# Four chained graph layers on eight cores: heads of the attention paired and grouped in TensorE's tiles, the label weights applied before the aggregation, and a new order of all steps

## Chip, cores and metric

The kernel runs on the 8 cores of one Trainium2 chip. Each core works alone on 4 of the 32 graphs; nothing is exchanged. The metric is the device time of the slowest core in microseconds (us), as the median of several runs.

## What is computed

Each graph has 256 nodes with 256 features (x) and a 256 x 256 integer matrix adj of zeros and ones with a full diagonal. Four layers follow one another; LN is a layer norm with gain and shift.

```python
# layer 0: 8 heads of 32 features, then a gelu MLP
n = LN(x); q, k, v = n @ wq + bq, n @ wk + bk, n @ wv + bv
p = softmax(q @ k.T / sqrt(32) + where(adj > 0, 0.1 * adj * adj, -inf))   # per head
x = x + (p @ v) @ wo + bo;   x = x + gelu(LN(x) @ w1 + b1) @ w2 + b2
# layer 1: 8 heads, no MLP
x = LN(x + softmax(where(adj == 0, -inf, q @ k.T / sqrt(32))) @ v @ Wo + bo)
# layer 2: one head of 256 features
x = LN(x + softmax(where(adj == 0, -inf, (x @ Wq) @ (x @ Wk).T / 16)) @ (x @ Wv) @ Wo + bo)
# layer 3: mean over neighbours for each label 1..4, then a gated update
agg = concat_d( (adj == d) / (rowsum(adj == d) + 1e-8) @ x );   out = relu(agg @ Wd.T + bd)
r, z = sigmoid(out @ Wri.T + x @ Wrh.T + ..), sigmoid(out @ Wzi.T + x @ Wzh.T + ..)
n = tanh(out @ Wni.T + bni + r * (x @ Wnh.T + bnh));   x = LN((1 - z) * n + z * x)
```

## The kernel before

A core holds two graphs at a time (s = 0 and 1), and does two such rounds. All dense products are kept at full precision by halves: a value is split into a rounded high half and the rest as a low half (names ending in h and l, or WH and WL for weights), and a product is three matmuls, high with high, high with low, low with high (`products`, L1262 to 1273, and `mm3`, L1255 to 1260, for the scores).

The order of the work is written out by hand: `STEPS` is a list of some 620 steps such as `("score", 0, 1, 5)`. Each engine walks the list (`walk`) and issues its own part of each step, so the list sets the order on all five engines at once; semaphores count finished steps. An engine takes its instructions strictly in the order of the list, so a step that waits holds up all that stands behind it on that engine.

One attention head is this chain. `score` on TensorE writes q k' of one head (2 blocks of 128 rows, 3 matmuls each, which use 32 of the 128 rows of the array) into PSUM bank 0 or 1, by the head's number. `score` on VectorE (L1081) adds the mask and the bias and finds the row's extreme while it moves the bank to `S` in SBUF, one instruction per block. `score` on ScalarE (L810) takes the exponential in place and sums the rows. `turn_p` on TensorE (L1440) transposes the result in 4 pieces into bank 2, and `turn_p` on ScalarE (L780) copies that to `PT`. `pv` (L1459) multiplies two heads' `PT` with `V` into bank 3, 32 columns of the array for each head. After 8 heads `heads` (L1100) divides by the row sums, and `proj` applies the output weights. TensorE's `score` of head h waits for VectorE's evictions of head h-2.

```python
            if h >= 2:                                   # TensorE, score
                wait(score_max, "score", 2, 4)
            ins = e.matmul(halved(3)[p:p + HD, c, :], V[:, s, k, one * HD:one * HD + HD], PT[:, one % 2, k, :],
```

Between the heads of one graph stand the steps of the other graph: its MLP (`up`, `down`), or its layers 2 and 3. Layer 2 makes its weighted rows in `z2` (L1551), divides them on VectorE (L1167), and transposes them (`turn(s, "z2")`). Layer 3 builds one mask per label (`masks`), counts neighbours by matmuls with a vector of ones (`count`, L1578), spreads the reciprocal counts over partitions by copies and transposes (`count_low`, `spread`, L1587), multiplies each mask with the node features (`agg`, L1606), scales (L1205), splits in halves (GpSimd L670, VectorE L1123) and applies the label weights (`wd`).

At the start the gain of the first norm is multiplied into q0, k0, v0 and that of the second into w1; the shifts are multiplied through the raw weights by matmuls with one column (`fold_first`, L1327, and `fold_w1`, L1348). GpSimd prepares mask and bias of each graph (`prep_bias`, `prep_mask`, L628 to 642), splits the later weights (`split`, L599 to 605) and makes the high halves (`high`, L670).

Of the kernel before, what the change touches and what calls it, by code (L numbers as in the profile page):

```python
# [12 lines left out]
F32R = mybir.dt.float32r  # L13
# [16 lines left out]
SLOTS = 3  # L30
# [25 lines left out]
for _n in DRAM:  # L56
# [4 lines left out]
COLS = ["ln1_g", "ln1_b", "ln2_g", "ln2_b", "bq0", "bk0", "bv0", "bq1", "bk1", "bv1",  # L61
# [5 lines left out]
ROWV = ["bo0", "b2", "bo1", "bo2", "g1", "be1", "g2", "be2", "g3", "be3"]  # L67
# [3 lines left out]
BAT = {"q0": 0, "k0": 2, "v0": 4, "q1": 6, "r": 8, "z": 10, "nh": 12, "b1": 14}  # L71
# [7 lines left out]
    ("gains",), ("warm", 22), ("load_x", 0, 0), ("first", "q0"), ("load_cols",), ("stats", 0, "in"), ("load_adj", 0, 0),  # L79
    ("load_first",), ("load_x", 1, 0), ("load_second",), ("load_adj", 1, 0), ("load_ring",), ("norm", 0, "in"),  # L80
    ("turn", 0, "in"), ("first_low", "q0"), ("first", "k0"), ("first", "v0"), ("turn_low", 0, "in"), ("first_low", "k0"),
    ("prep_copy", 0), ("prep_bias", 0), ("prep_mask", 0), ("fold_first",), ("qk", 0, 0), ("first_low", "v0"),
    ("qk_low", 0, 0), ("second",), ("stats", 1, "in"), ("v", 0, 0), ("norm", 1, "in"), ("residual", 0, "in"),
    ("score", 0, 0, 0), ("residual", 1, "in"), ("fold_w1",), ("turn_p", 0, 0, 0), ("prep_copy", 1), ("split", "w1", 0),
    ("score", 0, 0, 1), ("split", "w1", 1), ("score", 0, 0, 2), ("turn_p", 0, 0, 1), ("prep_bias", 1), ("score", 0, 0, 3),
    ("turn", 1, "in"), ("score", 0, 0, 4), ("split", "w1", 2), ("turn_low", 1, "in"), ("qk", 1, 0), ("v", 1, 0),
    ("prep_mask", 1), ("pv", 0, 0, 0), ("split", "w1", 3), ("pv", 0, 0, 1), ("qk_low", 1, 0), ("pv", 0, 0, 2),
    ("turn_p", 0, 0, 2), ("split", "w2", 0), ("split", "w2", 1), ("turn_p", 0, 0, 3), ("score", 0, 0, 5),
    ("score", 0, 0, 6), ("turn_p", 0, 0, 4), ("pv", 0, 0, 3), ("score", 0, 0, 7), ("turn_p", 0, 0, 5), ("split", "w2", 2),
    ("pv", 0, 0, 4), ("pv", 0, 0, 5), ("pv", 0, 0, 6), ("turn_p", 0, 0, 6), ("turn_p", 0, 0, 7), ("recip", 0, 0),  # L90
    ("pv", 0, 0, 7), ("split", "w2", 3), ("recip_turn", 0, 0), ("heads", 0, 0), ("heads_low", 0, 0), ("score", 1, 0, 0),
    ("score", 1, 0, 1), ("score", 1, 0, 2), ("proj", 0, "o0"), ("turn_p", 1, 0, 0), ("split", "q1", 0), ("split", "k1", 0),
    ("turn_p", 1, 0, 1), ("stats", 0, "mid"), ("pv", 1, 0, 0), ("score", 1, 0, 3), ("pv", 1, 0, 1), ("turn_p", 1, 0, 2),
    ("norm", 0, "mid"), ("score", 1, 0, 4), ("turn", 0, "norm"), ("residual", 0, "mid"), ("turn_low", 0, "norm"),
    ("split", "v1", 0), ("keeps", 0), ("split", "o1", 0), ("turn_p", 1, 0, 3), ("score", 1, 0, 5), ("pv", 1, 0, 2),
    ("pv", 1, 0, 3), ("turn_p", 1, 0, 4), ("up", 0, 0), ("up_low", 0, 0), ("turn_p", 1, 0, 5), ("up", 0, 1),
    ("up_low", 0, 1), ("score", 1, 0, 6), ("up", 0, 2), ("down", 0, 0), ("up", 0, 3), ("up_low", 0, 2), ("down", 0, 1),
    ("score", 1, 0, 7), ("up_low", 0, 3), ("down", 0, 2), ("down", 0, 3), ("fold_o1",), ("mlp_sum", 0), ("pv", 1, 0, 4),
    ("turn", 0, "sum"), ("pv", 1, 0, 5), ("pv", 1, 0, 6), ("turn_p", 1, 0, 6), ("turn_low", 0, "sum"), ("turn_p", 1, 0, 7),
    ("pv", 1, 0, 7), ("residual", 0, "x2"), ("qk", 0, 1), ("recip", 1, 0), ("qk_low", 0, 1), ("v", 0, 1),  # L100
    ("recip_turn", 1, 0), ("heads", 1, 0), ("fold2", 0), ("heads_low", 1, 0), ("proj", 1, "o0"), ("score", 0, 1, 0),
    ("stats", 1, "mid"), ("fold2", 1), ("score", 0, 1, 1), ("turn_p", 0, 1, 0), ("split", "wd", 0), ("score", 0, 1, 2),
    ("turn_p", 0, 1, 1), ("pv", 0, 1, 0), ("score", 0, 1, 3), ("norm", 1, "mid"), ("score", 0, 1, 4), ("pv", 0, 1, 1),
    ("turn_p", 0, 1, 2), ("turn", 1, "norm"), ("pv", 0, 1, 2), ("score", 0, 1, 5), ("turn_p", 0, 1, 3),
    ("turn_low", 1, "norm"), ("split", "wd", 1), ("split", "wd", 2), ("keeps", 1), ("pv", 0, 1, 3), ("turn_p", 0, 1, 4),
    ("score", 0, 1, 6), ("up", 1, 0), ("residual", 1, "mid"), ("up_low", 1, 0), ("turn_p", 0, 1, 5), ("up", 1, 1),
    ("pv", 0, 1, 4), ("up", 1, 2), ("up_low", 1, 1), ("down", 1, 0), ("up", 1, 3), ("split", "wd", 3), ("up_low", 1, 2),
    ("up_low", 1, 3), ("down", 1, 1), ("score", 0, 1, 7), ("down", 1, 2), ("down", 1, 3), ("mlp_sum", 1),
    ("turn", 1, "sum"), ("pv", 0, 1, 5), ("turn_p", 0, 1, 6), ("turn_p", 0, 1, 7), ("recip", 0, 1), ("split", "rh", 0),
    ("turn_low", 1, "sum"), ("pv", 0, 1, 6), ("pv", 0, 1, 7), ("qk", 1, 1), ("qk_low", 1, 1), ("residual", 1, "x2"),  # L110
# [1599 lines left out]
```

## Time and profile before

| what | value |
|---|---|
| median of 3 runs, slowest core | 473.07 us (472.38 to 477.28) |
| span of the profiled execution, slowest core (core 0) | 471.1 us |
| spans of the 8 cores | 461.4 to 471.1 us |
| TensorE busy, instructions | 413.0 us (88%), 2822 |
| VectorE busy | 240.4 us (51%) |
| ScalarE busy | 210.3 us (45%) |
| GpSimd busy | 165.7 us (35%) |

The span runs from the first to the last instruction of the slowest core; the measured time is that of the whole execution. Matmuls are pipelined, so the busy time of one line overlaps that of the next, and the time that a matmul takes from the stream is read from the distance between starts. In the profile's names `bank` is PSUM, `S` the scores and probabilities, `PT` the transposed ones, `WH`/`WL` the halves of the weights, `tTh`/`tTl` the halves of a transposed activation, `hf`, `hh`, `hl` a hidden activation and its halves, `nb` mask and bias. Some groups of the trace have the suffix x with the number of instructions.

### The profile page before, as it was taken

To read this page: it belongs to the slowest core of one execution; us is meant where nothing else is said; L and a number is where in the kernel's file an instruction comes from. 1 tells how busy PE (TensorE), PEld (TensorE's weight loads), DVE (VectorE), ACT (ScalarE), POOL (GpSimd) and SP (SyncE) were. 2 spreads that over 40 slices of the span, in tenths; PEclk is the share of its full clock that TensorE was granted. 3 is DMA by queue.
4 is the path that set the end of the run, shared out by engine and by line. 5 is a ranking of instruction groups with operands and counts; after the bars stand their busy time and mean duration, and the time that the engine had idled before them with its cause. 6 is when DMAs were issued, how large, how long until landed. Compare 5 with 4: busy or idle time off the path is not lost.

```text
span 471.1 us, 7620 instructions; the slowest of 8 cores (461.4 to 471.1 us)
## 1 busy us (share of the span) xinstructions
PE 413.0 (88%) x2822; PEld 348.6 (74%) x2822; DVE 240.4 (51%) x689; ACT 210.3 (45%) x535; POOL 165.7 (35%) x196
## 2 busy tenths in 40 slices
PE   5998779978888889799998899898999897789991
PEld 5987466957677757689776798596688766689991
DVE  3642244235424364555776646633633465877464
ACT  2334544824554454304663136584574664231221
POOL 5299823210517076323426325221112010213632
PEclk8756965999779978789998999799699899999996
DMA  7600310001301020000000000000000000000000
GB/s 213 213 1 2 90 45 24 0 24 46 112 1 46 24 59 10 0 24 1 23 24 10 14 1 1 24 2 1 1 1 0 1 1 2 1 0 1 2 22 22
DMA packets 7620, 12.82 MB, mean 27 GB/s; under 512 B 800, under 2 KB 3872, under 8 KB 7456
## 3 DMA queue, kind: packets, MB, share of 16 engines
q1 hardware_dynamic: 7584, 12.34, 8.8%
q8 instruction: 22, 0.36, 0.3%
q14 instruction: 14, 0.11, 0.1%
HBM read 11.29 MB, written 1.05 MB: 26 GB/s over the span
## 4 chain that ended last, share of the span: by engine, by line
PE 51%; DVE 9%; ACT 8%; issue 4%; POOL 3%; POOLq 0%; DVEq 0%
PE bank L1265 9%; PE bank L1272 8%; PE bank L1267 8%; PE bank L1459 5%; PE bank L1440 5%; PE bank L1258 3%; ACT S L810 3%; PE bank L1606 3%; ACT PT L780 2%; PE bank L1259 2%; PE bank L1260 2%; PE bank L1394 2%; DVE S L1081 2%; PE bank L1578 1%; PE bank L1551 1%
## 5 line engine op out<-in xcount | busy, mean ns | idle before, releaser
L810 ACT ACTIVATE S<-S,nmax 128x256 f32<-128x256 f32 x128 | 63.8, 499 | 53.9 <-DVE nmax L1081 53.8
L1081 DVE CUSTOM_DVE_ANT_0 S<-bank,nb 128x256 f32<-128x256 f32 x128 | 48.3, 420 | 40.3 <-PE bank L1260 40.1
L611 POOL TENSOR_TENSOR rstd<-rstd,power 128x2 f32<-128x2 f32 x20 | 15.1, 753 | 144.3 <-DVE rstd L1026 144.3
L780 ACT ACTIVATE PT<-bank 128x512 f32<-128x512 f32 x66 | 38.9, 590 | 45.4 <-PE bank L1440 37.7
L1440 PE MATMUL bank<-ident,S 128*128 128x128 f32 x256 | 50.2, 327 | 10.1 <-ACT PT L780 7.7
L1440 PEld LDWEIGHTS bank<-ident,S 128*128 128x128 f32 x256 | 33.6, 164 | 27.1 <-issue 12.0
L670 POOL TENSOR_SCALAR hh<-hf 128x512 fp32r<-128x512 f32 x31 | 20.9, 676 | 91.2 <-ACT hf L830 56.4
L1459 PE MATMUL bank<-PT,V 128*32 128x256 f32 x256 | 40.7, 447 | 10.3 <-ACT PT L780 9.6
L1265 PE MATMUL bank<-tTh,WH 128*128 128x256 f32 x176 | 49.7, 311 | 0.1
L1123 DVE TENSOR_TENSOR hl<-hf,hh 128x512 fp32r<-128x512 f32 x31 | 26.3, 850 | 45.0 <-POOL hh L670 45.0
L1267 PE MATMUL bank<-tTh,WL 128*128 128x256 f32 x176 | 47.3, 298 | 0.0
L1258 PE MATMUL bank<-kh,qh 32*128 32x256 f32 x128 | 43.0, 366 | 3.4 <-ACT nx L780 1.9
L1265 PEld LDWEIGHTS bank<-tTh,WH 128*128 128x128 f32 x176 | 36.7, 209 | 2.8 <-issue 2.2
L1267 PEld LDWEIGHTS bank<-tTh,WL 128*128 128x128 f32 x176 | 36.6, 208 | 0.0
L1259 PE MATMUL bank<-kl,qh 32*128 32x256 f32 x128 | 35.9, 308 | 0.0
L1260 PE MATMUL bank<-kh,ql 32*128 32x256 f32 x128 | 35.8, 307 | 0.0
L1258 PEld LDWEIGHTS bank<-kh,qh 32*128 32x128 f32 x128 | 24.4, 210 | 15.0 <-issue 9.6
L1459 PEld LDWEIGHTS bank<-PT,V 128*32 128x32 f32 x256 | 13.5, 121 | 25.2 <-ACT PT L780 11.9
L1272 PE MATMUL bank<-tTl,WH 128*128 128x256 f32 x176 | 29.7, 293 | 0.0
L1272 PEld LDWEIGHTS bank<-tTl,WH 128*128 128x128 f32 x176 | 25.7, 202 | 0.0
L1259 PEld LDWEIGHTS bank<-kl,qh 32*128 32x128 f32 x128 | 25.3, 217 | 0.0
L1260 PEld LDWEIGHTS bank<-kh,ql 32*128 32x128 f32 x128 | 25.3, 217 | 0.0
(256 smaller groups left out, 983.5 us busy)
## 6 DMA issues: line engine op xcount, KB each, us to landing
rc<-weights SPq DMA_DIRECT2D x22, 256.0 KB, 2.7
rowv<-rows SPq DMA_DIRECT2D x1, 1280.0 KB, 10.9
xin<-x SPq DMA_DIRECT2D x4, 256.0 KB, 2.9
adjb<-adj SPq DMA_DIRECT2D x4, 256.0 KB, 3.9
out<-res_y SPq DMA_DIRECT2D x4, 256.0 KB, 2.1
S<-weights SPq DMA_DIRECT2D x3, 256.0 KB, 5.5
hf<-weights SPq DMA_DIRECT2D x1, 512.0 KB, 11.5
res_y<-weights SPq DMA_DIRECT2D x1, 512.0 KB, 12.9
```

Of the source, the lines that this page charges most:

```text
L780: e.activation(dst, src, ACT.Copy).then_inc(done, 1)
L810: e.activation(S[:, h % SLOTS, r, :], S[:, h % SLOTS, r, :], ACT.Exp, bias=nmax[:, h % SLOTS, r:r + 1], scale=-1.0, accum_out=rsum[:, r, h ...
L1081: e.tensor_tensor_reduce(S[:, h % SLOTS, r, :], halved(h % 2)[:, r, :], nbias[s][a][:, r, :], 1.0, 3.3e38, ALU.add, ALU.min, nmax[:, h % S ...
L1123: tt(half_lo(t)[:, slot, :], half_f(t)[:, slot, :], f32(half_hi(t)[:, slot, :]), ALU.subtract).then_inc(done, 1)
L1258: e.matmul(dst, lh, rh, start=first, stop=False, skip_group_check=shared)
L1259: e.matmul(dst, lh, rl, start=False, stop=False, skip_group_check=shared)
L1260: return e.matmul(dst, ll, rh, start=False, stop=last, skip_group_check=shared)
L1265: e.matmul(dst, lh, rh, start=first and n == 0, stop=False, skip_group_check=True)
L1267: e.matmul(dst, *other, start=False, stop=False, skip_group_check=True)
L1272: ins = e.matmul(dst, *low, start=False, stop=last and n == len(terms) - 1, skip_group_check=True)
L1440: ins = e.transpose(halved(2)[:, k, r * P:r * P + P], S[:, h % SLOTS, r, k * P:k * P + P], ident[:, :])
L1459: ins = e.matmul(halved(3)[p:p + HD, c, :], V[:, s, k, one * HD:one * HD + HD], PT[:, one % 2, k, :], start=k == 0, stop=k == DC - 1)
```

## The change

The reference and the number formats stay. Nine things differ:

1. `pair` takes the place of TensorE's `score`: it issues the 12 matmuls of two heads (2i and 2i+1) in turn, so that neighbours in the stream use different 32-row strips of the array and different banks (0 and 1). It waits until VectorE has emptied both banks of the pair before.
2. `pv` runs once for 4 heads instead of once for 2, and takes the four in turn; `PT` has 4 buffers instead of 2, `S` has 4 instead of 3.
3. `count` moves from TensorE to VectorE: 8 comparisons with a row sum for each graph, each waiting for the one before; the reciprocals stay on the rows, so that `spread` and `count_low` go.
4. Layer 3 applies the label weights first: `wd` on the node features, `wd_low` splits the result from PSUM, `agg` multiplies with the mask, VectorE scales rows and adds up in `y`, and a new `turn_out` transposes the sum.
5. `z2` is computed transposed: `turn(s, "z2")` goes, ScalarE and VectorE split it from PSUM, and the division moves into the eviction of `proj(s, "vo2")`.
6. Gains and shifts of the first layer's two norms are applied to the rows (`centre` and `norm`), so that `fold_first`, `fold_w1` and the scaling of q0, k0, v0 and w1 by gains go; the gains come in by a DMA of their own, `load_ln`.
7. Two of the mask's steps go from GpSimd to VectorE (`prep_edge`, `prep_zero`).
8. SyncE's queue: `load_ln`, both x, then adj and weights, with the weights' ring ahead of v0, o0, the rows and w1.
9. `STEPS` is a new list of 605 steps. Table loads of ScalarE fall from 12 to 10 in the loop of the heads and the MLP.

```diff
-SLOTS = 3
+SLOTS = 4
 STEPS = [
-    ("gains",), ("warm", 22), ("load_x", 0, 0), ("first", "q0"), ("load_cols",), ("stats", 0, "in"), ("load_adj", 0, 0),
+    ("load_ln",), ("load_x", 0, 0), ("gains",), ("load_cols",), ("stats", 0, "in"), ("load_x", 1, 0),
...
-            def score(s, a, h):
+            def pair(s, a, i):
+                if i == 0:
                     wait(qk_lo, "qk_low", 4)
-                if h >= 2:
-                    wait(score_max, "score", 2, 4)
+                if t.recent("score"):
+                    wait(score_max, "score", 2)
...
                 for r in range(RT):
-                    ins = mm3(halved(h % 2)[:, r, :], ...)
+                    for n, (left, right) in enumerate(((qh, kh), (qh, kl), (ql, kh))):
+                        for one in (2 * i, 2 * i + 1):
+                            p = one % HPC * HD
+                            ins = e.matmul(halved(one % 2)[:, r, :], left[p:p + HD, s, c, r * P:r * P + P], right[p:p + HD, s, c, :],
+                                           start=n == 0, stop=n == 2)
                 ins.then_inc(score_mm, 1)
...
             def pv(s, a, h):
-                if h % 2 == 0:
-                    return
                 after(turn_p_ok, ("turn_p", s, a, h))
                 for k in range(DC):
-                    for one in (h - 1, h):
-                        c, p = one // HPC, one % HPC * HD
+                    for j in range(HPC):
+                        p, one = j * HD, c * HPC + j
...
-            def count(s):
-                wait(mask_ok, "masks", LABELS)
...
+            def count(s):                       # VectorE
+                for l in range(LABELS):
+                    for r in range(RT):
+                        if (l, r) != (0, 0):
+                            wait(cnt_ok, "count", LABELS * RT, LABELS * RT - l * RT - r)
+                        tsc(marks[:, :], adjf[s][:, r, :], float(l + 1), 0.0, ALU.is_equal, ALU.add,
+                            accum_out=rcnt[s][:, l * RT + r:l * RT + r + 1]).then_inc(cnt_ok, 1)
...
+            def wd_low(s, d):
+                tt(half_lo(t)[:, d % 2, :], bank[:, bk(t, 6 + d % 2), :], f32(half_hi(t)[:, d % 2, :]), ALU.subtract)
...
             def agg(s, d):                      # VectorE
-                tt(half_f(t)[:, d % 2, :]..., halved(bk(t, 6 + d % 2)), counts(t)[:, d, :]..., ALU.mult)
+                for r in range(RT):
+                    if d == 0:
+                        tsc(total, part, rate, None, ALU.mult).then_inc(agg_ok, 1)
+                    else:
+                        stt(total, part, rate, total, ALU.mult, ALU.add).then_inc(agg_ok, 1)
```

On TensorE, in the middle of the first attention block (graph 0, layer 0), before: one score (kh, kl with qh, ql), transposes of probabilities (ident, S) and the products with V.

```order
L1258 MATMUL bank<-kh,qh 128x256
L1259 MATMUL bank<-kl,qh 128x256
L1260 MATMUL bank<-kh,ql 128x256
L1258 MATMUL bank<-kh,qh 128x256
L1259 MATMUL bank<-kl,qh 128x256
L1260 MATMUL bank<-kh,ql 128x256
L1440 MATMUL bank<-ident,S 128x128 x4
L1459 MATMUL bank<-PT,V 32x256 x4
L1440 MATMUL bank<-ident,S 128x128 x8
L1459 MATMUL bank<-PT,V 32x256 x4
```

The same place on TensorE in the changed kernel:

```order
L1396 MATMUL bank<-ident,S 128x128 x4
L1383 MATMUL bank<-kh,qh 128x256 x2
L1383 MATMUL bank<-kl,qh 128x256 x2
L1383 MATMUL bank<-kh,ql 128x256 x2
L1383 MATMUL bank<-kh,qh 128x256 x2
L1383 MATMUL bank<-kl,qh 128x256 x2
L1383 MATMUL bank<-kh,ql 128x256 x2
L1413 MATMUL bank<-PT,V 32x256 x8
L1396 MATMUL bank<-ident,S 128x128 x4
```

Each kind of score matmul now comes twice in a row, once for each head of the pair, and V's products stand in groups of 8 for four heads.

On VectorE, in the second attention block (graph 1, layer 0), between two heads' evictions (ISA S,nmax), before: the low half of a transposed norm (tTl), the mask's minimum (keep) and the low halves of the MLP (hl).

```order
L1081 ISA S,nmax<-bank,nb 128x256
L1081 ISA nmax 128x1
L1060 TENSOR_TENSOR tTl<-bank,tTh 128x512
L1001 TENSOR_REDUCE keep<-nb 128x2
L1004 TENSOR_SCALAR keep<-keep 128x2
L1081 ISA S,nmax<-bank,nb 128x256
L1081 ISA nmax 128x1
L1081 ISA S,nmax<-bank,nb 128x256
L1081 ISA nmax 128x1
L1123 TENSOR_TENSOR hl<-hf,hh 128x512 x2
```

The same place on VectorE in the changed kernel, where marks and rcnt are the comparison and the counts of the neighbours:

```order
L1052 ISA S,nmax<-bank,nb 128x256
L1052 ISA nmax 128x1
L1031 TENSOR_TENSOR tTl<-bank,tTh 128x512
L1165 TENSOR_SCALAR marks,rcnt<-adjb 128x256 x8
L1169 TENSOR_SCALAR rcnt<-rcnt 128x8
L1172 RECIPROCAL rcnt<-rcnt 128x8
L1101 TENSOR_TENSOR hl<-hf,hh 128x512 x3
L1052 ISA S,nmax<-bank,nb 128x256
L1052 ISA nmax 128x1
```

The count of graph 1, ten instructions, now stands in one piece between the evictions of two pairs.

## Rows read from the trace of the kernel before

**Rows 1.** The page's head and busy times, and the core's clock.

```profile
span 471.1 us, 7620 instructions; the slowest of 8 cores (461.4 to 471.1 us)
PE 413.0 (88%) x2822; PEld 348.6 (74%) x2822; DVE 240.4 (51%) x689; ACT 210.3 (45%) x535; POOL 165.7 (35%) x196
core 0: 471.1 us, clock 0.882
```

**Rows 2.** Busy time of each engine in two stretches, with clock and DMA.

```profile
core 0: us, PE busy (x) PEld busy (x) DVE busy (x) ACT busy (x) POOL busy (x), PEclk, DMA share, GB/s
0.00:60.00 60.00, 48.63 (x280) 41.35 (x281) 23.50 (x81) 23.55 (x62) 42.07 (x51) 0.77 0.34 102
60.00:161.00 101.00, 89.31 (x557) 72.26 (x557) 39.23 (x119) 50.69 (x124) 29.11 (x35) 0.83 0.13 37
```

**Rows 3.** TensorE's timeline, one score alone: first, last, next step.

```profile
22.08 0.38 PE L1258 MATMUL bank<-kh,qh 32*128 32x256 f32 x1
...
22.99 0.38 PE L1348 MATMUL bank<-colv,hf 128*128 128x1 f32 x2
```

**Rows 4.** TensorE's timeline, two scores in a row (12 matmuls).

```profile
59.80 0.35 PE L1258 MATMUL bank<-kh,qh 32*128 32x256 f32 x1 [0.78 <-ACT nx L780]
...
60.12 0.39 PE L1258 MATMUL bank<-kh,qh 32*128 32x256 f32 x2
60.34 0.28 PE L1259 MATMUL bank<-kl,qh 32*128 32x256 f32 x2
...
60.82 0.28 PE L1260 MATMUL bank<-kh,ql 32*128 32x256 f32 x1
```

**Rows 5.** TensorE's timeline: products with V at two clocks, and z2's full-width ones.

```profile
154.68 1.06 PE L1459 MATMUL bank<-PT,V 128*32 128x256 f32 x8 [0.69 <-ACT PT L780]
131.02 1.79 PE L1459 MATMUL bank<-PT,V 128*32 128x256 f32 x8 [1.72 <-ACT PT L780]
400.05 1.89 PE L1551 MATMUL bank<-nx,hf 128*128 128x256 f32 x8
```

**Rows 6.** TensorE's timeline: a count's first rows and its successor, and the folds.

```profile
396.75 0.58 PE L1578 MATMUL bank<-ones_r,qh 128*128 128x2 f32 x4
398.54 0.36 PE L1265 MATMUL bank<-WH 128*128 128x256 f32 x1
10.26 5.28 PE L1327 MATMUL bank<-colv,S 128*128 128x1 f32 x24 [1.97 <-DMA S<-weights]
27.68 1.09 PE L1440 MATMUL bank<-ident,S 128*128 128x128 f32 x4
```

**Rows 7.** Groups by line: a head's work on ScalarE and VectorE; spread's transposes.

```profile
L810 ACT ACTIVATE S<-S,nmax 128x256 f32<-128x256 f32 x128 | 63.8, 499 | 53.9 <-DVE nmax L1081 53.8
L1081 DVE CUSTOM_DVE_ANT_0 S<-bank,nb 128x256 f32<-128x256 f32 x128 | 48.3, 420 | 40.3 <-PE bank L1260 40.1
L780 ACT ACTIVATE PT<-bank 128x512 f32<-128x512 f32 x66 | 38.9, 590 | 45.4 <-PE bank L1440 37.7 <-PE bank L1459 7.2
L810 ACT ACTIVATION_READ_ACCUMULATOR S<-S,nmax 128x1 f32 x128 | 23.9, 187 | 0.0
L1587 PE MATMUL bank<-ident,V 128*128 128x128 f32 x16 | 2.9, 313 | 2.0 <-DVE V L1194 2.0
```

**Rows 8.** Groups by line: VectorE's and GpSimd's instructions that go, come or move.

```profile
L1123 DVE TENSOR_TENSOR hl<-hf,hh 128x512 fp32r<-128x512 f32 x31 | 26.3, 850 | 45.0 <-POOL hh L670 45.0
L1060 DVE TENSOR_TENSOR tTl<-bank,tTh 128x512 fp32r<-128x512 f32 x21 | 14.5, 689 | 20.4 <-ACT tTh L780 20.4
L1039 DVE SCALAR_TENSOR_TENSOR nx<-res_y,mv,rowv 128x256 f32<-128x256 f32 x16 | 7.0, 478 | 0.0
L1081 DVE DVE_READ_ACCUMULATOR2_ANT nmax<- 128x1 f32 x128 | 10.6, 83 | 0.1
L629 POOL TENSOR_SCALAR nb<-adjb 128x512 f32<-128x512 f32 x4 | 7.7, 1932 | 0.3
L670 POOL TENSOR_SCALAR hh<-hf 128x512 fp32r<-128x512 f32 x31 | 20.9, 676 | 91.2 <-ACT hf L830 56.4 <-DVE hf L1205 25.9 <-ACT hf L876 4.8
```

More of the change, by code:

```diff
@@ new lines @@
+    ("wd", 1, 3), ("prep_bias", 1), ("wd_low", 1, 3), ("score", 0, 0, 6), ("agg", 1, 2), ("agg", 1, 3),
+    ("residual", 0, "in"), ("gates_hid", 1, "zn"), ("turn_out", 1), ("norm", 0, "fin"), ("count", 1), ("store", 0),
+    ("gates_hid", 1, "r"), ("relu", 1), ("turn", 1, "in"), ("relu_low", 1), ("turn_low", 1, "in"), ("turn_p", 0, 0, 6),
+    ("gates_out", 1), ("gates", 1), ("cand", 1), ("qk", 1, 0), ("turn_p", 0, 0, 7), ("recip_turn", 0, 0),
+    ("prep_mask", 1), ("recip", 0, 0), ("qk_low", 1, 0), ("pv", 0, 0, 7), ("pair", 1, 0, 0), ("heads", 0, 0),
@@ L180 @@
 ]
-LATE = ["turn_adj", "a2", "score2", "masks", "turn_p2", "count", "count_low", "z2", "spread", "hidden", "agg", "agg_low", "wd",
+LATE = ["turn_adj", "a2", "score2", "masks", "turn_p2", "z2", "z2_low", "wd", "wd_low", "agg", "turn_out",
         "relu", "relu_low", "gates_hid", "gates_out", "gates", "cand", "turn_back"]
 def in_late(step):
-    return step[0] in LATE or (step[0] in ("turn", "turn_low") and step[2] in ("l1", "z2", "l2")) or (
+    return step[0] in LATE or (step[0] in ("turn", "turn_low") and step[2] in ("l1", "l2")) or (
@@ L541, in load_adj @@
                     wait(adjT_mm, "turn_adj", alone=True)
+                    wait(rc_ok, "count", alone=True)
                 e.dma_start(adjb[:, s, :, :], adj_v[2 * ahead + s]).then_inc(adj_in[s], 16)
@@ L550, in load_x @@
                     wait(res_ok, "residual", alone=True)
-                    wait(spread_mm, "spread", alone=True)
                 e.dma_start(xin[:, s, :, :], x_v[2 * ahead + s]).then_inc(x_in[s], 16)
@@ L1077, in score @@
                     masked()
-                wait(score_mm, "score", alone=True)
+                after(score_mm, ("pair", s, a, h // 2))
                 for r in range(RT):
@@ new lines, in agg @@
+                for n, (half, ready_half, step) in enumerate(((half_hi(t), wd_hi, "wd"), (half_lo(t), wd_lo, "wd_low"))):
+                    after(ready_half, (step, s, d))
+                    for r in range(RT):
+                        for k in range(DC):
+                            ins = e.matmul(halved(bk(t, 4 + d % 2))[:, r, :], masks_of(t, s)[d][:, k, r * P:r * P + P], half[:, d % 2, k * D:k * D + D],
+                                           start=(n, r, k) == (0, 0, 0), stop=(n, r, k) == (1, RT - 1, DC - 1), skip_group_check=True)
@@ L1623, in gates_hid, with turn_out @@
+                ins.then_inc(agg_mm, 1)
+            def turn_out(s):
+                after(agg_ok, ("agg", s, LABELS - 1), 2)
+                for r in range(RT):
+                    for c in range(DC):
+                        ins = e.transpose(halved(bk(t, 4))[:, c, r * P:r * P + P], y[:, s, r, c * P:c * P + P], ident[:, :])
+                ins.then_inc(out_turned, 1)
             def gates_hid(s, which):
```

539 lines of the change are left out of this document (230 added, 309 removed), and 5 rows, old and new, of the table STEPS.

## Prediction

> **What bounds the kernel now.** I read the head of the profile's page first, then the clock of the core, the busy times by stretch, TensorE's timeline at a few places, and last the groups by line. TensorE is busy for 413.0 of 471.1 us; VectorE stands at 51%, ScalarE at 45%, GpSimd at 35% [rows 1]. So TensorE's stream is the path nearly everywhere, and the idle rest is 58 us. The first 60 us are the exception: TensorE is busy for 48.6 of them while GpSimd is at 42.1 of 60, and the granted clock is 0.77, against 0.83 in the next 101 us and 0.882 over the whole core [rows 1, 2]. A mean of 0.882 between the levels 1.2 and 2.4 GHz means the lower one for 23.6% of the time. The same 8 products with V take 1.06 us at the upper level and 1.79 us at the lower, a factor of 1.69 [rows 5], so a saving that I read at the upper level is worth 1 / (0.764 + 0.236 / 1.69) = 1.11 times as much over the kernel.
>
> The profiled execution is the sum's base: its span of 471.1 us lies 2.0 us under the median of the runs (473.07), and I add these 2.0 us at the end.
>
> **Scores in pairs.** A score alone holds TensorE from 22.08 to 22.99, 0.91 us for 6 matmuls [rows 3]. Where two scores follow each other, the 12 matmuls start between 59.80 and 60.82; the rows marked x2 show two matmuls inside 0.28 us, the time that a single one has in the last row [rows 4]. Those are the second half of one head and the first half of the next, which lie in different 32-row strips and in different banks. So strips do run side by side in this kernel; three of the 12 slots are saved already. With 0.2 us to the next step such a couple costs 1.22 us. Before, 40 scores stand alone and 12 couples follow each other: 40 x 0.91 + 12 x 1.22 = 51.0 us. After, all 12 matmuls of a pair alternate between strips, which makes 6 slots, the price of one score: 32 x 0.91 = 29.1 us. The difference of 21.9 us is 24 us with the clock's factor. If strips did not overlap at all in the new order it would be nothing.
>
> **Products with V in fours.** Eight of them, two heads side by side, take 1.06 us; eight matmuls of the full width (z2) take 1.89 us [rows 5], so two column strips side by side are nearly free. Four side by side are not in the trace. The bounds are 1.06 us for a group of 16 (free again; saves 17.0 us) and 2 x 1.06 (nothing saved). I take 1.15, near the lower end as two strips show: 16 x (2.12 - 1.15) = 15.5 us, with the factor 17 us.
>
> **Work that leaves TensorE.** A count holds it from 396.75 to 398.54, 1.79 us [rows 6]; four make 7 us. The 32 transposes of `spread` are busy for twice 2.9 us [rows 7]; without their overlap with neighbours I take 5. The first fold takes 5.28 us, the second lasts from 22.99 to 27.68, 4.7 us [rows 3, 6]. Behind the first, the projection waits in any case for low halves of weights that VectorE makes meanwhile, so of the 10 us I count 5.5. `turn_out` puts back the 16 transposes that z2 loses: zero. Together TensorE's path shrinks by 24 + 17 + 7 + 5 + 5.5 = 58.5 us, to 412.6.
>
> **What comes back.** VectorE loses 16 low halves at 0.850, 16 scalings, 8 spreads and 4 splits at about 0.69, and 8 divisions at 0.48: 37 us. It gains 16 low halves from PSUM at 0.689, 32 scalings and 16 centrings at 0.478, 8 mask steps that I put at 0.5 (GpSimd's 1.932 is no measure of them), and 32 comparisons with a row sum [rows 8]. Such a comparison is not in the trace; the bounds are 0.42 (the eviction's instruction alone) and 0.85 (that and a full wait for it), and I take eviction with accumulator, 0.420 + 0.083 = 0.50 [rows 7, 8], as the instruction has the same two parts. So 11.0 + 15.3 + 7.6 + 4 + 16 = 54 us, 17 more than before. At 257 of some 415 us VectorE is not the bound, but a count is one block of 4.3 us, and evictions, and behind them the next pair, queue up behind it. The first lies where VectorE waits for the rows of the DMA anyway; for the other three I count half, 6.5 us. (Wholly covered: 0; uncovered with the upper price: 20.)
>
> A pair waits until all four evictions of the pair before are done, (48.3 + 10.6) / 128 x 4 = 1.84 us [rows 7, 8], where a score waited for those of two heads back. In the new list a pair follows one of the same block at 24 places. Three have less TensorE work between than that (none, two groups of transposes, one projection); I add 3 us for all.
>
> GpSimd loses 20 high halves at 0.676, 8 mask steps at 1.93 and the scaling of w1 [rows 8], 32 us of 166. In most stretches it was idle and this is worth nothing, but some 10 us of it lie in the first 60 us, where it prepares the masks and weights that the first heads and the first MLP wait for. TensorE is idle for 11.4 us there [rows 2]; I count 7 us back. The ring's and the rows' DMAs change places, and VectorE's first eviction stands behind the arrival of the rows as it did before: zero.
>
> The sum: 412.6 + 6.5 + 3 - 7 = 415 us of span, 417 us measured.
>
> **Rivals.** *ScalarE and VectorE take over inside the heads.* A head costs ScalarE 2 x (0.499 + 0.187) + 0.590 = 1.96 us, a block of eight 15.7 us [rows 7], and the copies of q, k, v and norms bring it to about 19. After the change TensorE's own work in the five blocks with the least MLP work between the pairs is about 14 us: 4 x 0.91 + 2 x 1.15 + 8 x 0.65 for transposes (1.09 at the lower clock [rows 6], by 1.69), and some 3 of other steps. Then ScalarE ends last there, 5 us each: 25 us, 442 measured. For it speaks that ScalarE's copies of PT already wait 45 us, in a chain; against it that the work of the other graph still follows each block. The Trainium skill says the same as a rule: in "TensorEngine Tiling (Array Packing)", section "PSUM Bottleneck", tiling speeds up TensorE but not the emptying of PSUM, which may become the bottleneck. No row before the change decides it.
>
> *The idle time shrinks too.* Of the 58 us a good part is waiting behind scores and folds that go; if a third of it goes, 397 us.
>
> *The clock falls.* TensorE with less to do may be granted the lower level more often. If its share doubled to 47%, the factor would be 1.24 instead of 1.11, 12% more on about 320 us of stream: 38 us, 455. For it: the lowest clock is in the stretch with the most idle time [rows 2]. Against it: the idle share of the forecast is not larger than before's first 161 us.
>
> *The tiles do not overlap in the new order* (a change that doesn't do what it says): without the 24 us of the scores, 441. Rows 4 speak against it.
>
> *Slower: VectorE's queue holds every pair.* TensorE stands still at each pair until VectorE, in order, has come through what is queued before the four evictions. If this leaves 2.1 us bare at each of 32 pairs, it costs 67 us in place of the 3 above: 412.6 + 67 + 6.5 - 7 + 2 = 481. It decides from 1.8 us a pair, where it eats the 58.5 us. Against it: 21 of the 24 places have cover on TensorE.
>
> **How the numbers follow.** Forecast 417 (its own range 402 to 432): 0.46. ScalarE and VectorE: 0.22. Idle time shrinks: 0.13. Clock: 0.06. No overlap: 0.04. Slower: 0.06. Within 1%, a mixture that just cancels: 0.03. About 1% is what a measurement of this kernel can tell from no change. The range of 388 to 452 holds the first three cases and the one without overlap, and leaves out the clock, the slower case, no change and a tail. Faster: 0.46 + 0.22 + 0.13 + 0.06 + 0.04 = 0.91.
>
> **What would show it.** In the changed kernel's trace a pair of scores should take 0.9 us at the upper clock, with two starts in each slot; a group of 16 products with V 1.1 us; TensorE's busy time should be about 350 us; a comparison 0.5 us; the first block's division (`heads`) should come some 17 us earlier (5.5 + 7, and an eighth of the 41 us of pairs and fours). The forecast is wrong if ScalarE's exponentials no longer wait for VectorE inside the blocks and TensorE is idle for over 80 us, if the mean clock is under 0.8, or if waits of the pairs for VectorE exceed 20 us.

## The result, and the profile after

The changed kernel takes 378.38 us in the median (4 runs, 377.5 to 379.99), the kernel before 474.66 (4 runs). The ratio is 0.803, with a 95% interval of 0.799 to 0.807. The forecast was 417 us with a range of 388 to 452, so the sign was right and the gain, 96 us in place of 56, was larger than the range allowed. In some executions the cores of one die show a lower clock and run longer; the medians here are of all executions, the ratios leave those out.

The page's head and the core of the profile, to be read against [rows 1]:

```profile
span 375.3 us, 7345 instructions; the slowest of 8 cores (370.9 to 375.3 us)
PE 323.9 (86%) x2670; PEld 285.2 (76%) x2670; DVE 253.9 (68%) x768; ACT 208.2 (55%) x538; POOL 137.1 (37%) x164
core 0: 375.3 us, clock 0.962
```

The terms of the prediction's sum make 354.5 us of work for TensorE (413.0 less 58.5; "about 350" in its list of signs) and 60.6 us of idle time (58.1, plus 6.5 and 3, less 7). Measured are 323.9 and 51.4. These two differences, 31 and 9 us, are the whole miss of 40 us of span. Most of the first one is the clock: 354.5 us was reckoned with the old factor of 1.11. Core 0 now has 0.962, which is the lower level for 7.6% of the time, a factor of 1 / (0.924 + 0.076 / 1.69) = 1.03, and 354.5 x 1.03 / 1.11 is 329, an estimate. So some 25 us are the clock and 5 us the size of the work: TensorE's work was sized well, and its clock was not.

Busy times of the two stretches of [rows 2] (first core, same columns), where the clock was 0.77 and 0.83 and is now 0.94 and 0.97 (the third number from the end):

```profile
0.00:60.00 60.00, 44.64 (x359) 37.81 (x360) 42.24 (x152) 35.07 (x94) 36.61 (x48) 0.94 0.38 115
60.00:161.00 101.00, 90.69 (x739) 78.67 (x738) 67.71 (x199) 56.94 (x147) 43.98 (x50) 0.97 0.16 46
```

In the same 60 us TensorE now issues 359 matmuls in place of 280, and VectorE is busy for 42 us in place of 23.5. The first block's division (`heads`) begins at 44.2 us; it was at 59.7. That is 15.5 us earlier (forecast: 17). Its line before and after, with the first and the last start:

```profile
L1100 DVE TENSOR_TENSOR nx<-bank,nx x8: 681/692/693, 59.7 to 396.8; 128x512 f32<-128x512 f32 x8
```

```profile
L1071 DVE TENSOR_TENSOR nx<-bank,nx x8: 678/692/692, 44.2 to 308.8; 128x512 f32<-128x512 f32 x8
```

TensorE's timeline, a group of products with V and a pair of scores, against [rows 3 to 5]:

```profile
42.99 1.07 PE L1413 MATMUL bank<-PT,V 128*32 128x256 f32 x16 [0.69 <-ACT PT L754]
43.99 0.38 PE L1383 MATMUL bank<-kh,qh 32*128 32x256 f32 x2
...
44.69 0.28 PE L1383 MATMUL bank<-kh,ql 32*128 32x256 f32 x2
44.90 0.66 PE L1396 MATMUL bank<-ident,S 128*128 128x128 f32 x4
```

Sixteen products take 1.07 us (8 took 1.06), and a pair lasts from 43.99 to 44.90, 0.91 us, what one score took. Both as forecast. (A product with V is one matmul of the program and two instructions in the trace, so the 8 of the order above are 16 here.)

Groups by line, against [rows 7, 8]:

```profile
L784 ACT ACTIVATE S<-S,nmax 128x256 f32<-128x256 f32 x128 | 63.6, 499 | 13.3 <-DVE nmax L1052 12.9
L1052 DVE CUSTOM_DVE_ANT_0 S<-bank,nb 128x256 f32<-128x256 f32 x128 | 47.6, 418 | 11.7 <-PE bank L1383 11.3 <-POOL nb L634 0.3
L754 ACT ACTIVATE PT<-bank 128x512 f32<-128x512 f32 x64 | 37.8, 590 | 21.9 <-PE bank L1396 15.9 <-PE bank L1413 5.8
L1101 DVE TENSOR_TENSOR hl<-hf,hh 128x512 fp32r<-128x512 f32 x19 | 15.1, 802 | 23.8 <-POOL hh L662 23.7
L1165 DVE TENSOR_SCALAR_CACHE_REDUCE marks<-adjb 128x256 f32<-128x256 f32 x32 | 13.4, 418 | 1.0
```

The heads' instructions last as long as before; their waits shrank, the exponentials' from 53.9 to 13.3 us, the evictions' from 40.3 to 11.7, the copies' from 45.4 to 21.9. A comparison of a count takes 0.42 us and 0.08 for its accumulator (forecast 0.50).

What TensorE waited for (us in total, times, longest), the kernel before, then the changed one:

```profile
PE bank L1459 <- ACT PT L780: 9.6, 10, 1.7
PE bank L1440 <- ACT PT L780: 7.7, 12, 1.0
...
PE bank L1258 <- DVE nmax L1081: 1.4, 1, 1.4
```

```profile
PE bank L1348 <- DVE nx L1024: 16.1, 9, 9.4
PE bank L1396 <- ACT PT L754: 6.5, 9, 1.7
...
PE bank L1383 <- DVE nmax L1052: 3.6, 3, 1.7
...
PE bank L1413 <- ACT PT L754: 1.4, 3, 0.7
```

Products with V (L1459, now L1413) waited 9.6 us for copies on ScalarE and now wait 1.4. The prediction had counted no waits there. Pairs wait 3.6 us for evictions, 2.2 more than scores did (forecast 3). Of the 16.1 us for norms, 9.4 are the kernel's start.

### The profile page after: what moved, and what is told of

Same layout as the page of the kernel before. It is cut to its first block and busy times, and to the rows that moved or that the text cites. A ratio compares the mean times of both kernels' runs of the same rounds, so it can differ in the third digit from the quotient of the medians.

```text
span 375.3 us, 7345 instructions; the slowest of 8 cores (370.9 to 375.3 us)
## 1 busy us (share of the span) xinstructions
PE 323.9 (86%) x2670; PEld 285.2 (76%) x2670; DVE 253.9 (68%) x768; ACT 208.2 (55%) x538; POOL 137.1 (37%) x164
## 5 line engine op out<-in xcount | busy, mean ns | idle before, releaser
L784 ACT ACTIVATE S<-S,nmax 128x256 f32<-128x256 f32 x128 | 63.6, 499 | 13.3 <-DVE nmax L1052 12.9
L1052 DVE CUSTOM_DVE_ANT_0 S<-bank,nb 128x256 f32<-128x256 f32 x128 | 47.6, 418 | 11.7 <-PE bank L1383 11.3
L754 ACT ACTIVATE PT<-bank 128x512 f32<-128x512 f32 x64 | 37.8, 590 | 21.9 <-PE bank L1396 15.9
L1396 PE MATMUL bank<-ident,S 128*128 128x128 f32 x256 | 42.7, 288 | 7.5 <-ACT PT L754 6.5
L1246 PE MATMUL bank<-WH,tTh 128*128 128x256 f32 x120 | 32.5, 302 | 1.8 <-ACT tTh L754 1.8
L1101 DVE TENSOR_TENSOR hl<-hf,hh 128x512 fp32r<-128x512 f32 x19 | 15.1, 802 | 23.8 <-POOL hh L662 23.7
L1248 PE MATMUL bank<-WL,tTh 128*128 128x256 f32 x120 | 30.7, 288 | 0.0
L662 POOL TENSOR_SCALAR hh<-hf 128x512 fp32r<-128x512 f32 x19 | 11.8, 623 | 49.5 <-ACT hf L804 19.9
L1348 PE MATMUL bank<-ident,nx 128*128 128x128 f32 x64 | 14.4, 336 | 16.4 <-DVE nx L1024 16.1
L1383 PE MATMUL bank<-kh,qh 32*128 32x256 f32 x128 | 21.9, 339 | 5.9 <-DVE nmax L1052 3.6
L1246 PEld LDWEIGHTS bank<-WH,tTh 128*128 128x128 f32 x120 | 23.4, 195 | 3.8 <-ACT tTh L754 1.6
L599 POOL TENSOR_TENSOR WL<-rc,WH 128x512 fp32r<-128x512 f32 x18 | 24.2, 1343 | 1.5
L784 ACT ACTIVATION_READ_ACCUMULATOR S<-S,nmax 128x1 f32 x128 | 24.1, 189 | 0.0
```

What stands on the lines that cost most here:

```text
L599: e.tensor_tensor(lo, part, f32(hi), ALU.subtract).then_inc(split_lo, 1)
L754: e.activation(dst, src, ACT.Copy).then_inc(done, 1)
L784: e.activation(S[:, h % SLOTS, r, :], S[:, h % SLOTS, r, :], ACT.Exp, bias=nmax[:, h % SLOTS, r:r + 1], scale=-1.0, accum_out=rsum[:, r, h ...
L1052: e.tensor_tensor_reduce(S[:, h % SLOTS, r, :], halved(h % 2)[:, r, :], nbias[s][a][:, r, :], 1.0, 3.3e38, ALU.add, ALU.min, nmax[:, h % S ...
L1101: tt(half_lo(t)[:, slot, :], half_f(t)[:, slot, :], f32(half_hi(t)[:, slot, :]), ALU.subtract).then_inc(done, 1)
L1246: e.matmul(dst, lh, rh, start=first and n == 0, stop=False, skip_group_check=True)
```

## Experiments

All runs beside the kernel before on the same chip. "Against changed" is (ratio - 0.8029) x 474.66 us; the intervals make it good to some 2 to 4 us. count_one, heads_less and old_thin leave work out, so their results are not those of the reference.

```
run            median us   ratio (95%)              against changed
pairs_apart    392.59      0.830 (0.825 to 0.835)     +13
fours_apart    378.77      0.802 (0.798 to 0.806)       0
both_apart     392.69      0.833 (0.828 to 0.837)     +14
twos_late      392.29      0.829 (0.823 to 0.836)     +13
twos_early     409.23      0.865 (0.861 to 0.869)     +29
heads_old      426.02      0.891 (0.884 to 0.898)     +42
old_stream     447.93      0.949 (0.943 to 0.954)     +69
all_old        455.91      0.967 (0.960 to 0.973)     +78
count_twice    395.94      0.836 (0.827 to 0.845)     +16
count_one      378.48      0.802 (0.798 to 0.806)       0
count_spread   386.10      0.815 (0.811 to 0.819)      +6
masks_pool     381.44      0.804 (0.795 to 0.812)       0
heads_less     384.59      0.814 (0.805 to 0.823)      +5
old_pairs      475.39      1.003 (0.998 to 1.007)   (kernel before: +1)
old_thin       476.74      1.000 (0.995 to 1.006)   (kernel before:  0)
old_pv_late    474.53      0.999 (0.994 to 1.004)   (kernel before:  0)
singles        405.15 and 413.68, 399 to 436, no interval
```

### The overlap taken away: pairs_apart, fours_apart, both_apart

```diff
-                for r in range(RT):
-                    for n, (left, right) in enumerate(((qh, kh), (qh, kl), (ql, kh))):
-                        for one in (2 * i, 2 * i + 1):
+                for one in (2 * i, 2 * i + 1):
+                    for r in range(RT):
+                        for n, (left, right) in enumerate(((qh, kh), (qh, kl), (ql, kh))):
...
-                for k in range(DC):
-                    for j in range(HPC):
+                for k, j in [(k, j) for two in ((0, 1), (2, 3)) for k in range(DC) for j in two]:
```

> The changed kernel with its two scores of a pair issued one after the other (six matmuls of one head, then six of the next) in place of alternating; everything else as changed. What strips still overlap is what two scores in a row showed before: 12 matmuls from 59.80 to 60.82, 1.02 us of starts, against 0.71 us in a pair (20.41 to 21.11). So 32 x 0.31 = 10 us more stream. Theory 1 (the granted clock follows how much of TensorE's time goes to narrow matmuls that run alone): clock 0.93 instead of 0.96, and some 12 us on top of the 10, about 400 us. Theory 2 (the clock follows the idle gaps of TensorE, which this leaves alone): clock 0.96, 388 us. Theory 3 (pairs are not what the time hangs on, other engines end last): under 382 us.

> The changed kernel with the 16 products with V of four heads issued as two groups of two heads, as before, in place of four column strips side by side. A group of 16 takes 1.07 us, a group of 8 took 1.06: 16 times up to 1.05 us, 11 to 17 us more stream with some overlap left at the seam. Theory 1 (clock follows narrow work that runs alone): clock 0.93, about 405 us. Theory 2 (clock follows idle gaps): clock 0.96, 390 to 395 us. Theory 3 (other engines end last): under 384 us.

> Both of these at once: the new order and everything else of the change, without the new overlap of strips. Stream 21 to 27 us longer. Theory 1: the clock falls most of the way back to 0.88, to about 0.90, and the time is 420 to 430 us. Theory 2: clock 0.95 or more, 400 to 405 us. Theory 3: under 390 us. If the time is the sum of the two single runs' differences, the two parts are independent.

pairs_apart cost 13 us: theory 2's 10 us and little more. Its clock, 0.945 and 0.951 on the two dies, lies between the 0.93 of theory 1 and the 0.96 of theory 2, so neither theory of the clock is confirmed. TensorE's timeline of it, where x1 and x2 tell how many matmuls a slot holds:

```profile
44.25 0.38 PE L1383 MATMUL bank<-kh,qh 32*128 32x256 f32 x1
...
44.60 0.39 PE L1383 MATMUL bank<-kh,qh 32*128 32x256 f32 x2
```

fours_apart cost nothing, but not for theory 3's reason. Its timeline:

```profile
37.01 1.09 PE L1413 MATMUL bank<-PT,V 128*32 128x256 f32 x16 [0.17 <-ACT PT L754]
```

The two groups of 8, issued one behind the other, still took 1.09 us together: the edit undid nothing. The Trainium skill says in "TensorEngine Tiling (Array Packing)", section "Key Properties", that different tiles can execute in parallel; the trace agrees with 1.09 us, and shows that neighbours in the queue do so without being interleaved. both_apart is pairs_apart once more, so all three of its forecasts missed. An undo of the fours has to put other work between.

### TensorE's old work put back: twos_late, twos_early, heads_old, old_stream, all_old, singles

A step `pv2` for the two heads turned first is set into the list, just ahead of the fourth head's transposes (twos_late) or right behind the second's (twos_early):

```diff
+            def pv2(s, a, h0, h1):
...
+                for h in (h0, h1):
+                    e.wait_ge(turn_p_ok, t.total_at[("turn_p", s, a, h)])
+                pv_some(s, a, (h0, h1))
```

> The changed kernel with each group of 16 products with V cut in two, as other work of TensorE stands between the halves: the first two turned heads of a group just before the transposes of the fourth, the other two where all four stood. (The run fours_apart left them next to each other, and its 16 still took 1.09 us.) Price by the stream: 16 more groups of 8 at 1.06 us, less what they share now, 16 x 1.05 = 17 us; no new wait, as the copies that the first half needs are older than those the fourth transposes need. Theory A (TensorE's stream is the path): 393 to 396 us. Theory B (ScalarE's copies end last there, so TensorE has the time): under 384 us.

> The same, but the first two heads' products right behind the transposes of the second of them, as the old list often had it. TensorE then stands for the copy of these transposes on ScalarE, 0.69 us a time (11.8 us of waits ahead of products with V before, 1.7 us now). Theory A: 17 us of stream and up to 11 us of waits, 395 to 407 us, 3 us or more above twos_late. Theory B (the wait is only moved, and the later transposes wait less for it): as twos_late.

twos_late +13, just under the 393 us of theory A and far from theory B. twos_early +29, just above the 407 us of theory A; that is 17 more than twos_late, all of it waiting. TensorE's waits of twos_late, then of twos_early; the line is that of the products with V:

```profile
PE bank L1405 <- ACT PT L755: 1.1, 2, 0.8
```

```profile
PE bank L1405 <- ACT PT L755: 20.9, 20, 3.9
```

So in the new order the fours are worth 13 us by overlap, and 17 against products that stand right behind the transposes. The kernel before did not wait so long there: 9.6 us, of which 1.4 are left. So some 8 us of idle time went with the move, and twos_early puts back 11 us of waits that were not there before. Theory B fell.

heads_old is twos_early with the edit of pairs_apart; old_stream adds the narrow work:

```diff
+            def columns(n):
+                for _ in range(n):
+                    e.matmul(bank[:, 3, 0:1], ident[:, :], ident[:, 0:1], start=True, stop=True)
...
+                for _ in range(16):
+                    e.matmul(bank[:, bk(t, 4), 0:CW], WH[:, WAT["o0"], 0:P], WH[:, WAT["o0"], 0:CW], start=True, stop=True)
+                for _ in range(8):
+                    e.transpose(bank[:, bk(t, 4), 0:P], ident[:, :], ident[:, :])
```

> twos_early and pairs_apart together: the heads' products as TensorE did them before, in the new order. If the parts add up: 14 us of pairs_apart and what twos_early costs, 410 to 420 us at a clock of 0.94. If the clock follows narrow work that runs alone, more than the sum: clock 0.91, 425 us or more.

> heads_old, and TensorE's other old work put back as idle copies whose results nobody reads: 28 one-column products at the start (as the two folds had), and 16 two-column products and 8 transposes ahead of each z2 (as the counts and spreads had). TensorE then does nearly all that it did before, in the new order, with VectorE, ScalarE and GpSimd as changed. Theory S (the whole gain is TensorE's work, and the clock follows it): 455 to 475 us, clock 0.90 or lower. Theory O (the new order and the other engines' part count by themselves): the parts alone, 415 + 9 + 7 + 4 = 430 to 440 us, clock 0.93 or more, and the rest up to 474 is the order's.

heads_old +42 is the sum of its parts (13 + 29), a little above the 420 us expected, as twos_early was; its clock is 0.954 and 0.946 on the two dies, not the 0.91 of narrow work that costs more than the sum. old_stream adds 27. It fits neither theory: above O's 440, below S's 455. Its dies and those of the kernel before and the changed one (span and clock):

```profile
die 0 (median of its cores): 442.6 us, clock 0.925
die 1 (median of its cores): 440.9 us, clock 0.932
```

```profile
die 0 (median of its cores): 467.1 us, clock 0.901
die 1 (median of its cores): 462.6 us, clock 0.912
```

```profile
die 0 (median of its cores): 373.4 us, clock 0.965
die 1 (median of its cores): 373.7 us, clock 0.965
```

With the work put back, about two thirds of the clock's rise are gone.

singles moves the second head of a pair one step of TensorE later at 25 pairs; all_old is old_stream with that:

```diff
-                for r in range(RT):
...
+                scores(s, a, 2 * i + t.first(s, a, i))
+            def one(s, a, i):
+                scores(s, a, 2 * i + 1 - t.first(s, a, i))
```

> The changed kernel with the second head of each pair issued one step of TensorE later than the first, at the 25 of 32 pairs whose second eviction stands behind that step (7 pairs stay as two heads in a row). This takes the overlap at the seam away too, which pairs_apart left. A score alone is 0.91 us: 25 x 0.91 + 7 x 0.31 = 25 us more stream. If this is the real price of the pairs: 400 to 408 us at a clock of 0.93 to 0.95. If the 14 us of pairs_apart are all that there is in them: 390 to 396 us.

> The run singles once more. The price of the pairs with the seams: 24 us by the prediction, 400 to 405 us; if it is the 14 us of pairs_apart alone, 390 to 395 us.

> old_stream and singles together: TensorE does all that it did before, with hardly any overlap at the seams left, in the new order and with the other engines as changed. By adding up: 448 + 6 to 13 = 454 to 461 us. What lacks to 475 is what the new order and the moved work of VectorE and GpSimd are worth by themselves, 14 to 21 us. If it reaches 470 us or more, nothing is left for them.

singles was too scattered to be priced (399 to 436 us in its two helpings); in its first trace the dies' medians are 391.1 and 391.6 us, against 386.4 and 385.5 in pairs_apart, a hint of some 5 us for the seams. It stays open whether they are worth more than the 9 us between old_stream and all_old. all_old is at 0.967 (0.960 to 0.973): with nearly all of TensorE's old work the new kernel is still 13 to 19 us faster, about the 14 to 21 expected. In the traces (mean of the cores) TensorE is then busy for 395 us where it was 405, at a clock of 0.925 in place of 0.905, and idle for 54 where it was 60.

### The old order: old_pairs, old_thin, old_pv_late

old_pairs issues pairs at even heads in the kernel before:

```diff
-                if h >= 2:
-                    wait(score_max, "score", 2, 4)
+                if h % 2:
+                    return
+                if h >= 2:
+                    wait(score_max, "score", 2, 2)
...
+                        for one in (h, h + 1):
```

> The kernel before, in its old order, with one edit: at an even head TensorE issues the scores of that head and the next, alternating between their strips, and at the odd head none. The stream gets 21.9 us shorter by the count of the prediction. Constant clock, as the prediction took it: 0.88, 451 us. Theory 1 (narrow work): clock 0.91 or more, 440 us or less. Theory 2 (gaps; the old order's gaps stay, and a pair now waits for all evictions before it): clock 0.88 or lower, 451 to 460 us.

It gained nothing (460 us at the most were expected, 475 measured). The page's busy line and TensorE's waits of this run:

```profile
PE 392.9 (83%) x2822; PEld 329.2 (70%) x2822; DVE 242.6 (52%) x689; ACT 209.9 (45%) x535; POOL 166.4 (35%) x196
```

```profile
PE bank L1463 <- ACT PT L780: 12.3, 12, 2.0
PE bank L1431 <- DVE nmax L1081: 9.9, 7, 2.4
PE bank L1444 <- ACT PT L780: 9.2, 15, 1.0
```

TensorE worked 20 us less [rows 1] and waited 20 us more: for evictions 9.9 in place of 1.4, for ScalarE's copies 21.5 in place of 17.3, the rest in small ones. Its clock did not rise:

```profile
die 0 (median of its cores): 466.3 us, clock 0.887
die 1 (median of its cores): 468.9 us, clock 0.886
```

old_thin replaces the folds' and counts' narrow products by one matmul each; old_pv_late has `PT` with three buffers and 17 `pv` steps behind the next `turn_p`:

```diff
-                for n, name in enumerate(FIRST):
-                    for m in range(DC):
-                        for c in range(DC):
...
+                ins = e.matmul(bank[:, 3, 0:3 * DC], raw("q0", 0)[:, 0:P], colv[:, 0:3 * DC], start=True, stop=True)
...
-        PT = sb("PT", [P, 2, DC, D])
+        PT = sb("PT", [P, 3, DC, D])
```

> The kernel before, with one wider matmul in place of each of the two folds' one-column products and of each count's 16 two-column products (the folded biases and the label counts are then not computed); all else, the waits too, as before. Stream 16 us shorter. As the prediction counted it (5.5 us for the folds, 7 us for the counts, constant clock): 460 to 463 us, clock 0.88. If the clock follows narrow work that runs alone: clock 0.90 or more and 450 us or less. If the old order turns the gain into waits, as in old_pairs: 470 us or more.

> The kernel before, in the old order, but with three buffers for the turned scores in place of two, and the products with V of two heads issued behind the next head's transposes where they stood ahead of them (17 of 32 places). Nothing is computed less. TensorE stood 9.6 us ahead of these products for ScalarE's copies. If these waits are what holds the old order: 464 us or less. If the wait only moves to the next step: 470 us or more.

Nothing in either. In old_thin TensorE works some 11 us less, where 16 were expected, and stands idle for 13 us more (mean of die 1: busy 391.6 in place of 402.4, idle 73.7 in place of 61.0). In old_pv_late the waits ahead of the products fell from 9.6 to 3.5 us (core 0), but those ahead of the transposes rose from 7.7 to 10.4, and the mean clock of the cores was 0.889, where the kernel before had 0.905. Fours in the old order weren't tried.

### VectorE and GpSimd: count_twice, count_one, count_spread, masks_pool

```diff
-                for l in range(LABELS):
-                    for r in range(RT):
+                for n in range(2 * LABELS * RT):
+                    l, r = n % (LABELS * RT) // RT, n % RT
```

> The changed kernel with the 8 comparisons of each label count done twice on VectorE: 4 more blocks of 8 x (0.42 + 0.08) = 4.0 us. The prediction charged 6.5 us for three half-covered blocks. If that was right: 384 to 387 us. If VectorE has the time there: under 380 us. If VectorE holds the pairs: more than 390 us.

+16, nearly the 4 x 4.0 us added. TensorE (core 0) then waits for a low half of the MLP's hidden layer behind such a block, 8.0 us where it was 0.8:

```profile
PE bank L1253 <- DVE hl L1101: 8.0, 4, 4.0
```

Not all of the 16 us are such waits: the mean clock of the cores was 0.943 in place of 0.965, and TensorE was busy for 328 us with the same work in place of 321 (mean of the cores).

From this I took the counts for a loss of 17 us inside the changed kernel. Two runs were to show it, one with a single comparison, one with the counts in pieces (`("tally", s, l)` ahead of each `up_low`):

```diff
-                for l in range(LABELS):
-                    for r in range(RT):
...
+                tsc(marks[:, :], adjf[s][:, 0, :], 1.0, 0.0, ALU.is_equal, ALU.add,
+                    accum_out=rcnt[s][:, 0:1]).then_inc(cnt_ok, 1)
```

> The changed kernel with one comparison in place of the eight of each label count (the counts are not computed): 4 blocks of 4.0 us become 4 of 0.5. If the counts stand uncovered, as count_twice says (17 us for four more): 364 to 368 us. If only the second helping was uncovered: over 374 us. The prediction's charge of 6.5 us: 372 us.

> The changed kernel with each count cut into four pieces of two comparisons (1.0 us), a piece ahead of each low half of the MLP's hidden layer, where VectorE stands 23.8 us over 19 waits for GpSimd's high half. All work is done. If a block of 4 us is the loss and a piece of 1 us beside a wait costs nothing: 362 to 370 us, faster than the changed kernel. If VectorE has no time there either: 376 to 382 us.

That theory fell. Without the counts the time is the same, so they cost nothing where they stand; cut up, they cost 6 us. That the blocks lie in gaps of VectorE that just hold them is my reading of it. Doubling measured the price of more work, not of the work that is there.

masks_pool moves `prep_edge` and `prep_zero` into GpSimd's walk:

```diff
-            walk(e, t, {"prep_edge": prep_edge, "prep_zero": prep_zero, "gains": gains_first, "first_low": first_low,
+            walk(e, t, {"gains": gains_first, "first_low": first_low,
...
+            walk(e, t, {"split": split, "prep_copy": prep_copy, "prep_bias": prep_bias, "prep_mask": prep_mask, "prep_edge": prep_edge, "prep_zero": prep_zero,
```

> The changed kernel with the 8 mask steps (the comparisons that write the second mask tile) back on GpSimd, at the same places of the order. GpSimd is 37% busy, so by its load alone nothing changes but the first block's mask, 2 us later: 378 to 381 us. If it matters that VectorE's and GpSimd's work on SBUF stand apart: their instructions get longer where they meet, and the time is over 384 us.

No difference within 1%: the 16 us of mask work on GpSimd (8 at 2.0 us; 0.49 to 0.68 on VectorE) were not on the path.

### Less work in the new order: heads_less

```diff
-                    for n, (left, right) in enumerate(((qh, kh), (qh, kl), (ql, kh))):
+                    for n, (left, right) in enumerate(((qh, kh), (qh, kl))):
...
-                for k in range(DC):
+                for k in range(1):
```

> The changed kernel with less of TensorE's work inside the heads: the third product of each score and the second half of each product with V are left out (so scores and heads are not the full ones). 2 of 6 slots of 0.117 us in 32 pairs and 2 of 4 slots of 0.24 us in 16 groups: 7.5 + 7.7 = 15 us less stream. If the stream bounds the new order: 363 to 366 us. If the order stands at the edge and the rest ends last as soon as TensorE gets shorter: 374 to 379 us.

It leaves out the third product of each score and the second half of each product with V. No gain: 0.805 to 0.823 against 0.799 to 0.807, so a small loss is not shown, and the time lies above both forecasts. Waits and the clock both took the work back. Its second die:

```profile
die 1 (median of its cores): 374.6 us, clock 0.948
```

In the mean of this die's four cores TensorE is busy for 314 us in place of 321 in the changed kernel, and idle for 61 in place of 52. The clock was lower in every execution: that of the middle core was 0.93 to 0.95 in the six runs, 0.96 to 0.97 in the four of the changed kernel. So the new order does not turn this cut of TensorE's work into time either. It charges for more and pays nothing for less, as with the counts.

## Why the prediction was wrong

**The clock's factor, kept constant: failed.** This is the step that decided, some 25 of the 40 us. I read "0.882" from the slowest core and carried 1.11 through the sum; the slowest core of the changed kernel has 0.962, a factor of 1.03 (the dies' medians rose from 0.901 and 0.912 to 0.965). Putting nearly all of TensorE's work back in the new order lowered the clock to 0.93, so about two thirds of the rise go with that work and the rest with the order or the other engines. But shorter work in the heads alone, with more waiting beside it, lowered the clock too: the pairs in the old order (old_pairs, 0.887 and 0.886) and the cut in the new one (heads_less). So what raised it stays open. The rival that the clock falls pointed the wrong way for the whole change. Its argument, that the clock is low where TensorE is idle, did not hold: the idle share rose from 12.3% to 13.7%, and the clock rose with it.

**Idle time, kept but for three small terms: failed, 9 us.** The sum had 60.6 us, measured are 51.4. The rival "the idle time shrinks too", at 0.13, pointed the right way, but 58.1 to 51.4 is far from its third. The part that the waits show stands ahead of the products with V: 9.6 us fell to 1.4, and the term for the fours held 17 us of overlap (13 measured) and nothing for these waits.

**Scores in pairs:** 24 us forecast; 13 for the interleaving, and some more for the seams, unpriced. The pair's 0.91 us was right.

**Work that leaves TensorE:** 17.5 us forecast, 27 measured (old_stream less heads_old, with what the clock adds, on copies put back into the new order).

**The counts on VectorE:** +6.5 forecast, 0 measured (count_one). "Half covered" was wrong: all were covered.

**Waits of pairs and the first block:** 3 against 2.2: right. The first block came 15.5 us earlier, 17 forecast, but that agreement is luck. The 7 us from GpSimd's lighter load did not come: up to `heads` TensorE was idle for 11.3 us before and is idle for 13.1 now, and the masks' part is nothing (masks_pool). TensorE's work up to there fell from 48.4 to 31.1 us, while the clock rose from 0.77 to 0.92, worth some 5 us by the factor above (an estimate), which the forecast didn't have.

**The rivals.** ScalarE and VectorE did not take over: the exponentials' waits fell to 13.3 us, but TensorE is idle for 51, not over 80. Yet heads_less may show the start of it: with less TensorE work nothing is gained, though a lower clock took a part. The Trainium skill's rule ("TensorEngine Tiling (Array Packing)", section "PSUM Bottleneck"), that tiling does not speed up the emptying of PSUM, agrees with old_pairs, where the wait for evictions rose from 1.4 to 9.9 us. The slower case did not come: pairs wait 3.6 us in all.

**What the sum could not see.** I read TensorE's busy share of 88% as "its stream is the path", so that each microsecond removed counts. In the old order that was false: 20 us less of scores, or some 11 us less of narrow products, gained nothing. Similar work put into the new order costs about its price in the stream or more. By the runs, the 94 us (by the ratio) split into 42 for the heads' work and its waits, 27 for narrow work, 9 for seams, and 16 for the order and the other engines' part. But this split holds for work put back, and 11 of the 42 are waits that the kernel before did not have; so it is no account of what was gained. That the order is what turns removed work into time is argued from these two sides; the new work in the old order as a whole wasn't run. What of the order does it, and what raises the clock by itself, stays open.

## What to carry to other kernels

In a kernel with a fixed order, a busy share near 90% does not say that time taken off that engine is gained: single edits in the old order measured zero here, and the gain came only together with an order made for the shorter steps. Doubling a piece of work prices more of it; only leaving it out prices what is there, and both are needed. Forecast busy time, idle time and clock as three terms, each with its own range to both sides; the clock of the cores in one execution already ran from 0.882 to 0.917.

## What the runs showed of the hardware that was not expected

Groups in different column strips overlap when they merely follow each other: 16 products in 1.09 us without interleaving. The clock did not follow one cause: narrow work put back lowered it (0.954 and 0.946 in heads_old, 0.925 and 0.932 in old_stream), 20 us less of scores in the old order went with a lower one too (0.901 and 0.912 to 0.887 and 0.886, old_pairs), 10 us more idle time went with a lower one than the changed kernel's 0.965 in count_twice (0.948 and 0.940), and 15 us more left it where it was (twos_early):

```profile
die 0 (median of its cores): 402.9 us, clock 0.969
die 1 (median of its cores): 404.2 us, clock 0.965
```
